# Transposing attention outputs and next rows' x in the load from DRAM, in a transformer block on 8 cores

**Trace summary.** How to read it: one execution, slowest core, us unless ns; L and a number is a source line. 1 busy time by engine, 2 the same in 40 slices (tenths; PEclk the granted TensorE clock), 3 DMA queues, 4 the chain that set the end, 5 groups by cost and what they waited for, 6 DMA issues and landing times.

```text
span 3445.0 us, 95779 instructions; the slowest of 8 cores (3403.1 to 3445.0 us)
## 1 busy us (share of the span) xinstructions
PE 3135.4 (91%) x39184; PEld 1978.0 (57%) x39184; DVE 1651.7 (48%) x2901; ACT 2331.7 (68%) x2672; POOL 372.9 (11%) x377
## 2 busy tenths in 40 slices
PE   5569899899998999999998999998999999999997
PEld 3334576457655457656655556755765545765763
DVE  5566534652366662573246574266125555146122
ACT  5557667775666776786566686677566677678664
POOL 1331001000122000100012200010002100000011
PEclk9889899999999999999999999999999999999998
DMA  8887747523454533432265533343236342242258
GB/s 219 187 140 157 163 128 142 136 90 94 123 108 107 144 95 119 135 106 87 92 139 108 144 108 102 114 132 103 87 102 120 69 119 77 76 108 69 68 111 135
DMA packets 205649, 401.50 MB, mean 117 GB/s; under 512 B 90672, under 2 KB 94960, under 8 KB 195056
## 3 DMA queue, kind: packets, MB, share of 16 engines
q1 hardware_dynamic: 183328, 306.18, 29.4%
q0 software_dynamic: 21904, 89.21, 16.6%
HBM read 300.06 MB, written 146.64 MB: 130 GB/s over the span
## 4 chain that ended last, share of the span: by engine, by line
PE 76%; DVE 12%; DMA 6%; issue 3%; ACT 2%; SPq 1%; POOL 0%; POOLq 0%; DVEq 0%; ACTq 0%
PE ps_f L850 14%; PE ps_s L865 13%; PE ps_v L881 12%; PE ps_f L790 11%; PE ps_f L841 11%; PE ps_f L801 7%; PE ps_f L833 6%; PE ps_t L812 1%; DVE junk L1061 1%; DVE h_sb L1082 1%; DVE gs L1087 1%; DVE junk L1060 1%; ACT attn L911 1%; DVE gy L1097 1%; DMA tok<-xnd 1%
## 5 line engine op out<-in xcount | busy, mean ns | idle before, releaser
L911 ACT ACTIVATE attn<-ps_s 128x1024 bf16<-128x1024 f32 x2048 | 1981.9, 1024 | 982.6 <-PE ps_s L865 982.4
L881 PEld LDWEIGHTS ps_v<-v_sb,attn 128*128 128x128 bf16 x16384 | 629.1, 98 | 245.5 <-issue 122.2
L881 PE MATMUL ps_v<-v_sb,attn 128*128 128x65 bf16 x16384 | 681.4, 195 | 86.4 <-DVE ostg L1174 73.8
L865 PE MATMUL ps_s<-q_sb,k_sb 64*128 64x512 bf16 x4096 | 643.7, 388 | 41.9 <-ACT attn L911 39.7
L850 PEld LDWEIGHTS ps_f<-w_sb,h_sb 128*128 128x128 bf16 x8192 | 465.2, 99 | 107.5 <-issue 107.3
L850 PE MATMUL ps_f<-w_sb,h_sb 128*128 128x128 bf16 x8192 | 506.9, 221 | 6.0 <-DVE h_sb L1082 5.5
L790 PE MATMUL ps_f<-xn_T,wq_sb 128*128 128x512 bf16 x1984 | 483.7, 388 | 28.4 <-DVE gy L1097 12.6
L841 PE MATMUL ps_f<-xng_T,w_sb 128*128 128x512 bf16 x2048 | 491.3, 384 | 13.0 <-DMA w_sb<-w1d 6.4
L790 PEld LDWEIGHTS ps_f<-xn_T,wq_sb 128*128 128x128 bf16 x1984 | 177.3, 99 | 315.5 <-issue 145.2
L841 PEld LDWEIGHTS ps_f<-xng_T,w_sb 128*128 128x128 bf16 x2048 | 182.1, 98 | 303.0 <-issue 122.3
L1165 DVE TENSOR_TENSOR y_sb<-ps_f,b_sb 128x512 f32<-128x512 f32 x64 | 44.3, 692 | 529.7 <-PE ps_f L850 529.7
(11 more groups left out here) (96 smaller groups left out, 1794.4 us busy)
## 6 DMA issues: line engine op xcount, KB each, us to landing
w_sb<-w1d SPq DMA_DIRECT2D x256, 256.0 KB, 3.0
w_sb<-w2d SPq DMA_DIRECT2D x64, 1024.0 KB, 5.3
out<-ost POOLq DMA_DIRECT2D x64, 512.0 KB, 6.2
xst<-x SPq DMA_DIRECT2D x48, 512.0 KB, 5.2
out<-xst SPq DMA_DIRECT2D x48, 512.0 KB, 4.3
wq_sb<-wqkvd SPq DMA_DIRECT2D x92, 256.0 KB, 3.3
tok<-od SPq DMA_DIRECT2D x64, 256.0 KB, 3.7
od<-ostg SPq DMA_DIRECT2D x126, 128.0 KB, 3.4
```

Source lines behind the costliest of these rows:

```text
L865: mm = eng.matmul(ps_s[i][:, par * 512:(par + 1) * 512], k_sb[64 * par:64 * par + 64, p % 2, kt * 128:(kt + 1) * 128], q_sb[64 * par:64 * ...
L881: mm = eng.matmul(ps_v[:, par, q * 65:(q + 1) * 65], attn[:, g % 2, i, par, q * 128:(q + 1) * 128], v_sb[:, p % 2, kt, par, 0:65], start=( ...
L911: eng.activation(attn[:, g % 2, i].rearrange("p a q -> p (a q)"), ps_s[i][:, :], AF.Exp, scale=0.125)._wait_ge(*SCORE.at((g, i))).then_inc ...
```

**Old kernel.**

- time, median of 3 runs: 3444.46 us
- lowest and highest: 3435.92, 3822.24 us
- time of the profiled execution: 3446.88 us
- its span, slowest core (the 8 cores: 3403.1 to 3445.0): 3445.0 us
- VectorE busy in the span: 1651.7 us (48%)
- weight loads of TensorE, beside the matmuls: 1978.0 us (57%)
- mean granted TensorE clock, slowest core: 0.962
- bytes moved by DMA, mean rate: 401.50 MB, 117 GB/s

**Reference program.**

```python
xn = layernorm(x)
# attention: 16 heads of 64, no mask
q, k, v = (xn @ w.T + b for w, b in (...))
attn = softmax(q @ k.T / 8)                  # per head
a = (attn @ v) @ wo.T + bo
# feed-forward on the better half of the tokens
scores = xn @ w_router
top_scores, top_idx = top_k(scores, 1024)    # per sequence
sel = xn[top_idx]
y = gelu(sel @ W1 + b1) @ W2 + b2            # 1024 -> 4096 -> 1024
f = xn;  f[top_idx] += sigmoid(top_scores) * y
out = x + a + f
```

**Modification.** The tiles `ot` (all sequences) and `xt` (sequences 1 to 3) are no longer units of TensorE. SyncE issues `dma_start_transpose` from `od` straight into `oT`, one per tile, now with four slots, and from `xnd` straight into `xn_T`, one per 512 tokens. Gathered tiles (`gt`) and `xt` of sequence 0 stay on TensorE. In the last 32 steps of a sequence the first 4 steps take no projection units, and an output tile is ready for projection a step later than before.

```diff
-COST = {..., "ot": 2, "gt": 2, "xt": 2, "fl": 0, "p7": 1, "o7": 1}
+OTSLOTS = 4
+COST = {..., "gt": 2, "xt": 2, "fl": 0, "p7": 1, "o7": 1}
 def first_projections(r):
-    units = [("xt", r, t) for t in range(8)]
-    for n in range(4):
-        units += [("q", r, 0, n), ("k", r, 0, n), ("v", r, 0, n)]
-        if n < 2:
-            units += [("xt", r, t) for t in range(4 * n + 8, 4 * n + 12)]
-    return units
+    return [(w, r, 0, n) for n in range(4) for w in ("q", "k", "v")]
 def out_projection(r, tiles):
...
+    return [("o", r, mt, n) for mt in tiles for n in range(2)]
 def ready(self, unit):
-        if kind in ("ot", "o"):
-            return self.rows_stored(r, unit[2]) + (5 if r == self.R - 1 else 3)
+        if kind == "o":
+            return self.rows_stored(r, unit[2]) + (6 if r == self.R - 1 else 4)
 def place_row(self, r):
-            whole = 12 * 8 + (32 if l // 32 == 7 else 0)
+            whole = 12 * 8
-                elif part and (behind or not able):
+                elif part and (l // 32 < 7 or l % 32 >= 4) and (behind or not able):
 def loads(self):
+        for n, (_, r, mt, _) in enumerate(self.out_tiles):
+            s = max(self.rows_stored(r, mt) + 1, step["f2", r, 1, 7, 3])
+            if n >= OTSLOTS:
+                s = max(s, step[("o",) + self.out_tiles[n - OTSLOTS][1:3] + (1,)])
+            put(sp, s, "outs", n)
+        for r in range(1, R):
+            for n in range(4):
+                put(sp, max(step["v", r - 1, PAIRS - 1, 3], self.ln_step(r, 4 * n + 3) + 5), "xt", r, n)
 # SyncE
-            if kind == "tok":
...
-                eng.dma_start(out=tok[:, n % TOKSLOTS, :], in_=src[u[2] * 128:(u[2] + 1) * 128, :]).then_inc(...)
+            if kind == "outs":
+                n = t[1]
+                _, r, mt, _ = plan.out_tiles[n]
+                eng.wait_ge(*OSTG[mt // 4 % 2].at(plan.rows_stored(r, mt) // STEPS - 1))
+                eng.wait_ge(*FILL.at(("f2", r, 1, 7, 3)))
+                if n >= OTSLOTS:
+                    eng.wait_ge(*FILL.at(("o",) + plan.out_tiles[n - OTSLOTS][1:3] + (1,)))
+                eng.dma_start_transpose(out=oT[:, n % OTSLOTS], in_=od[r % 2][mt * 128:(mt + 1) * 128, :]).then_inc(...)
+            elif kind == "xt":
+                r, n = t[1], t[2]
+                eng.wait_ge(*FILL.at(("v", r - 1, PAIRS - 1, 3)))
+                for k in range(2):
+                    eng.wait_ge(*XNST[k].at((r, 4 * n + 2 + k)))
+                eng.dma_start_transpose(out=xn_T[:, :, n * 512:(n + 1) * 512], in_=xnd[r % 2][n * 512:(n + 1) * 512, :]).then_inc(*XTL[n].up(r, 16))
 # TensorE: q, k, v of pair 0 wait for XTL[n], o for its OUTS; the units "ot" are gone
 # ScalarE
-            elif u[0] == "ot":
-                eng.activation(oT[:, mt % 2], ps_t[turn % 2][:, :, :], AF.Identity)...
 # VectorE
-            elif kind == "xt":
-                v(eng.tensor_copy(xn_T[:, :, t * 128:(t + 1) * 128], ps_t[turn % 2][:, :, :]), out)
```

More of the change, by code:

```diff
@@ L50 @@
 TOKSLOTS = 3
+OTSLOTS = 4
 WQSLOTS = 4
 RING = 4
-COST = {"q": 8, "k": 8, "v": 8, "o": 8, "f1": 8, "f2": 8, "ot": 2, "gt": 2, "xt": 2, "fl": 0, "p7": 1, "o7": 1}
+COST = {"q": 8, "k": 8, "v": 8, "o": 8, "f1": 8, "f2": 8, "gt": 2, "xt": 2, "fl": 0, "p7": 1, "o7": 1}
 def row_projections(r, p):
@@ L215, in banks @@
                 self.turns.append(u)
-        self.token_tiles = [u for u in self.order if u[0] in ("ot", "gt", "xt")]
+        self.token_tiles = [u for u in self.order if u[0] == "gt"]
+        self.out_tiles = [u for u in self.order if u[0] == "o" and u[3] == 0]
+        self.out_index = {u[1:3]: n for n, u in enumerate(self.out_tiles)}
         self.token_index = {u: n for n, u in enumerate(self.token_tiles)}
@@ L236, in loads @@
         for n, u in enumerate(self.token_tiles):
[L237 to L245, removed]
+            s = step[self.token_tiles[n - TOKSLOTS]] if n >= TOKSLOTS else 0
+            put(pool, max(s, self.rank_step(u[1], 15) + 6), "gather", n)
+        for n, (_, r, mt, _) in enumerate(self.out_tiles):
[6 more added lines that the diff above has]
+                put(sp, max(step["v", r - 1, PAIRS - 1, 3], self.ln_step(r, 4 * n + 3) + 5), "xt", r, n)
         for r in range(R):
@@ L322, in loads @@
         rank = {"pow": 0, "gather": 1, "scatter": 1, "oadd": 2, "oadd7": 3, "comb": 3, "cvw1": 4, "cvwq": 4, "cvw2": 4, "cvwo": 4, "base": 5,
-                "tok": 0, "w1": 1, "w2": 1, "wq": 1, "bv": 1, "wo": 1, "bo": 1, "x": 2, "ostage": 3, "scst": 2, "scld": 2, "combld": 2, "xnst": 4, "basest": 4}
+                "outs": 0, "xt": 0, "w1": 1, "w2": 1, "wq": 1, "bv": 1, "wo": 1, "bo": 1, "x": 2, "ostage": 3, "scst": 2, "scld": 2, "combld": 2, "xnst": 4, "basest": 4}
         for tasks in sp + pool:
@@ L401, in _write_program @@
     BASE0, XN0 = signals("BASE0", 2), signal("XN0")
-    TOK, GATH = signals("TOK", TOKSLOTS), signals("GATH", TOKSLOTS)
+    GATH, OUTS, XTL = signals("GATH", TOKSLOTS), signals("OUTS", OTSLOTS), signals("XTL", 4)
     WQ0, WQL, BVL = signals("WQ0", WQSLOTS), signals("WQL", WQSLOTS), signals("BVL", 2)
@@ L460, in _write_program @@
         bo_sb = es.enter_context(nc.sbuf_tensor("bo_sb", [128, D], F32))
-        oT = es.enter_context(nc.sbuf_tensor("oT", [128, 2, DT, 128], BF16))
+        oT = es.enter_context(nc.sbuf_tensor("oT", [128, OTSLOTS, DT, 128], BF16))
         ost = es.enter_context(nc.sbuf_tensor("ost", [128, 2, D], F32))
@@ L526, in emptied @@
         u = plan.turns[turn]
-        if u[0] == "ot" or u[0] == "xt" and u[1] == 0:
+        if u[0] == "xt":
             return ACT.at(("out of bank", turn))
@@ L544, in task @@
             kind = t[0]
-            if kind == "tok":
+            if kind == "outs":
                 n = t[1]
[L547 to L555, removed]
+                _, r, mt, _ = plan.out_tiles[n]
[3 more added lines that the diff above has]
+                    eng.wait_ge(*FILL.at(("o",) + plan.out_tiles[n - OTSLOTS][1:3] + (1,)))
+                eng.dma_start_transpose(out=oT[:, n % OTSLOTS], in_=od[r % 2][mt * 128:(mt + 1) * 128, :]).then_inc(*OUTS[n % OTSLOTS].up(n, 16))
+            elif kind == "xt":
[4 more added lines that the diff above has]
+                eng.dma_start_transpose(out=xn_T[:, :, n * 512:(n + 1) * 512], in_=xnd[r % 2][n * 512:(n + 1) * 512, :]).then_inc(*XTL[n].up(r, 16))
             elif kind == "w1":
@@ L615, in task @@
                 if r > 1 and p == 0 and c < 2:
-                    eng.wait_ge(*FILL.at(("ot", r - 2, ST - 1)))
+                    eng.wait_ge(*OUTS[plan.out_index[r - 2, ST - 1] % OTSLOTS].at(plan.out_index[r - 2, ST - 1]))
                 eng.dma_start(out=od[r % 2, c * 512:(c + 1) * 512, p * 128:(p + 1) * 128].rearrange("(q p) d -> p q d", p=128), in_=ostg[:, b % 2]).then_inc(*OSTG[b % 2].up(b, 16))
@@ L697, in task @@
                 eng.wait_ge(*VEC.at(("index", r)))
-                eng.wait_ge(*FILL.at(plan.token_tiles[n - TOKSLOTS]))
+                if n >= TOKSLOTS:
+                    eng.wait_ge(*FILL.at(plan.token_tiles[n - TOKSLOTS]))
                 if r == 0:
@@ L773, in bank_free, with x_there @@
                 eng.wait_ge(*emptied(plan.turn[u] - 2))
+        def x_there(r, n):
+            if r == 0:
+                eng.wait_ge(*ACT.at(("xnT", 0, 4 * n + 3)))
+            else:
+                eng.wait_ge(*XTL[n].at(r))
         def unit(u):
@@ L785, in unit @@
                 if p == 0:
-                    eng.wait_ge(*(ACT if r == 0 else VEC).at(("xnT", r, 4 * n + 3)))
+                    x_there(r, n)
                 if n == 0:
@@ L801, in unit @@
                         mm = eng.matmul(bank[:, i * 128:(i + 1) * 128], xn_T[:, k, kt * 128:(kt + 1) * 128], wq_sb[:, w % WQSLOTS, k, :], start=(k == 0), stop=(k == DT - 1))
[L802 to L806, removed]
-                else:
-                    eng.wait_ge(*(GATH if kind == "gt" else TOK)[n % TOKSLOTS].at(n))
+            elif kind in ("xt", "gt"):
+                if kind == "xt":
+                    eng.wait_ge(*ACT.at(("xn0", u[2])))
+                    src = xn0[:, u[2], :]
+                else:
+                    n = plan.token_index[u]
+                    eng.wait_ge(*GATH[n % TOKSLOTS].at(n))
                     src = tok[:, n % TOKSLOTS, :]
@@ L827, in unit @@
                 _, r, mt, n = u
+                at = plan.out_index[r, mt]
                 if n == 0:
                     eng.wait_ge(*WOL.at(r))
-                    eng.wait_ge(*ACT.at(("oT", r, mt)))
+                    eng.wait_ge(*OUTS[at % OTSLOTS].at(at))
                 heads = heads_of(u)
                 for k in range(heads):
-                    mm = eng.matmul(bank[:, :], oT[:, mt % 2, k, :], wo_sb[:, k, n * 512:(n + 1) * 512], start=(k == 0), stop=(k == heads - 1))
+                    mm = eng.matmul(bank[:, :], oT[:, at % OTSLOTS, k, :], wo_sb[:, k, n * 512:(n + 1) * 512], start=(k == 0), stop=(k == heads - 1))
             elif kind == "f1":
@@ L1102, in tiles_o @@
```

(8 more changed lines are left out.)

**Effect.** Change in run time: -0.67%.

The changed kernel takes 3417.93 us (median of 4 runs, 3413.86 to 3419.26), the kernel before 3440.80 us; the ratio is 0.9933, 95% interval 0.9913 to 0.9952. It is faster by about 23 us (17 to 30), where 63 were forecast.

What follows compares the result with a forecast made beforehand. TensorE was taken to bound the kernel, busy 3135.4 of 3445.0 us. Sum: 3444 - 72 (transposes) - 15 (x waits) + 9 (x loads) + 15 (stores and last sequence) = 3381 us, range 3330 to 3490.

Steps and rivals of the forecast that it cites:

- 896 transposes leave TensorE, worth 72 us: TensorE's transposes of loaded tiles: taking out 896 of 1152, at 0.081 us each, shortens the kernel by 72 us.
- Waits for x tiles save 15 us: TensorE ahead of the transposes: of 19.6 us idle waiting for loads of x, 15 us counted as saved.
- x's transposing loads cost about 3 us in each of three sequences: Next sequence's x loads: 1 MB transposes of 11 to 16 us against 13 us available, costing about 3 us each time.
- The rival: x loads: 1 MB transpose takes 42 us, TensorE waits some 60 us per sequence, 3540 us; slower by over 2%: 0.23.
- Four output tiles are held ahead: Output projection's transposing loads: one tile used about every 10 us, so twice 3.7 us landing is hidden; nothing counted.
- 15 us for the stores of attention's outputs: SyncE's queue: these stores wait behind transposing loads, their two buffers already behind 73.8 us of waits; 15 us with last sequence.

**Why the prediction was wrong.**

The prediction was 3381 us, 3330 to 3490; measured were 3418 us, 23 us faster than before (3441 us) and not 63. The range held the time; the gain was about a third of that forecast.

- *896 transposes leave TensorE, worth 72 us, and the time follows since TensorE bounds the kernel.* The size was right: their row went from 93.0 us (1152 transposes) to 25.0 us (256), 68 us.
- *Waits for x tiles save 15 us; x's transposing loads cost about 3 us in each of three sequences.* It was better than that. The row's 19.6 us of waiting for x tiles went, a 1 MB transpose landed in 9.4 us, and TensorE waited for none of the twelve. With x alone moved to the DMA the kernel took 3376.63 us, ratio 0.983 (0.980 to 0.986): that half carries the whole gain. The rival, a 1 MB transpose of 42 us, did not occur; by the prediction's own terms it comes to 3552 us and not 3540.
- *Four output tiles are held ahead and one is used about every 10 us, so even twice the plain landing time of 3.7 us is hidden.* This is the step that failed: it put the outputs' transposing loads at nothing. For the steady course it holds, as TensorE waited only 3.5 us in all for output tiles. But at the start none is held ahead, because the four slots lie in the feed-forward's space. The four transposes are issued together when the feed-forward ends, take 7.97 us of SyncE's time at the first such end, and stand ahead of the bias of the output projection and of the scores. The bias load landed 13.6 us after issue (6.7 us with x alone moved); VectorE waited 76.5 us for it in four places, and TensorE 64.3 us for VectorE's bias add, against 5.9 us before. With the outputs alone moved to the DMA the kernel took 3466.80 us, ratio 1.008 (1.005 to 1.011): TensorE's saving of about 39 us (512 transposes at 0.076 us, the 68 us over 896) was more than given back.
- *15 us for the stores of attention's outputs, which queue behind the transposing loads, and for the last sequence.* A wait of that size came, but not by that way. TensorE's waits for VectorE ahead of the attention products rose from 73.8 to 87.7 us, 14 us. VectorE, however, never waited for a store of the attention outputs, before or after, so the 73.8 us were not a sign of full buffers. With x alone moved the wait was 67.6 us, and with the output tiles loaded plainly 88.1 us. So the rise belongs to the outputs' half, and not to its transposing. That the size fits is luck.

The main cause of the small gain is the 64 transposing loads of the attention outputs, which are issued from the end of each feed-forward on, the first four of a sequence ahead of the bias and the scores. X alone gives a ratio of 0.983 (58 us faster), and with the outputs added it is 0.9933. With TensorE's 39 us, that half loses some 74 us (an estimate from these ratios, 35 and 39). Two parts of the loss were measured:

- *The transposing itself.* With those 64 loads made plain, in the same places of the queue, the ratio went from 0.9933 to 0.9828, 36 us of the 3440 (the intervals lie at least 15 us apart). That is about half of the loss: the ratio is then that of x alone, and the 39 us are still not gained.
- *The place and the order.* With the bias load put ahead of the four tiles the wait for it went (64.3 to 8.4 us) but 28.8 us came back through VectorE, which now waited for the scores, and the slowest core gained 6 us, the median of the eight cores 21. With bias and scores both ahead the ratio was 0.9887 (0.986 to 0.991), about 16 us. With the tiles loaded ahead of the feed-forward's end it was 0.9889 (0.984 to 0.994), 15 us on the slowest core with intervals that overlap, and 31 us on the median core, where plain loads gave 36 as well. In these last two kernels the wait moved to the accumulating stores of the output tiles: VectorE waited 98.3 and 86.0 us for them, 7.4 us in the kernel before. A first theory, that the order alone was at fault and that at least 33 us would come back, fell with the two changes of order.

A third part was not tested. The output projection's units follow each other more closely, after a stall and with no transposes of output tiles between them: the first eight bias adds of the first sequence took 35 us both in the changed kernel and in that with plain loads, 42 us before and 41 us with x alone moved. VectorE's long waits for the accumulating stores may come from this rather than from slow stores, which landed in 5.8 us in the median (6.2 before). No run changed the two buffers of the stores or the spacing.

Which of the parts is the largest is not shown, nor that they add up: neither early tiles nor the mended order was tried together with plain loads. On the slowest core the stretch was nearly full before the change too: in the 40 us after the first two feed-forwards its DMA engines were busy for shares of 0.88 and 0.80, against 0.47 from 400 to 800 us. That this fullness is what makes the next load late is argued and not shown, as no run lightened the stretch. What in a transposing load costs the 36 us is open as well: its issue (1.24 us against 0.32) and its packets (58368 more in the whole run) changed together, and no run parts them.

**What to carry to other kernels.**

Before a load is moved to the DMA's transpose, look at the stretch in which it will be issued and not at the average: what stands behind it in the same queue, how full the DMA engines are there (a share of 0.88 here, against 0.47 from 400 to 800 us), and from when its destination is free, as a slot that shares space with a large tile can't be filled ahead. Measure the halves of such a change apart; here x alone gave 1.7% and the outputs alone cost 0.8%. A stall on one late load is no promise of its own length: here mending it handed the wait to the next load, and then to the stores.

**What the runs showed of the hardware.**

- SyncE took 1.24 us to issue a transposing load of 256 KB and 5.58 us for one of 1 MB, in the medians of the changed kernel, and 0.32 us for a plain load. Single ones of 256 KB took up to 9.5 us, up to 13.1 and 13.2 us in the two kernels that issued the bias load first, and at most 2.5 us in the one that issued a sequence's first three tiles ahead of the feed-forward's end. They landed in 4.6 and 9.4 us, where the plain tile of the same place landed in 3.5 us and a plain 1 MB load, of other data and at other places, in 5.3 us. These are the views of one line in the changed kernel, and in that with plain tiles (ns min, median, max):

```profile
L545 SPq DMA_TRANSPOSE oT<-od x64: 1231/1239/9543, 892.0 to 3359.7; - x64
```
```profile
L551 SPq DMA_TRANSPOSE xn_T<-xnd x12: 4639/5584/6872, 785.2 to 2436.5; - x12
```
```profile
L545 SPq DMA_DIRECT2D oT<-od x64: 319/320/1305, 895.0 to 3324.9; - x64
```

- The Trainium skill, page "Advanced Engine Details and Errata", section "X-Bar Transpose (TRN2)", states: "TRN2 transpose DMAs are as fast as regular DMAs". By this case's trace they are not: 1 MB in 9.4 us is 112 GB/s, against 198 GB/s for the plain load's 5.3 us, a 256 KB tile in the same place landed in 4.6 us against 3.5, and the kernel with plain tiles was 1% faster. The measurement decides.
- The transposing loads moved the same bytes in smaller packets: 306633 packets in the run against 248265 with the 64 tiles loaded plainly, both over 401.4 MB. In the same 40 us of the same core, DMA engines busy for a share of 0.88 moved 171 GB/s with them, and 205 GB/s at 0.84 with plain tiles.
- After a stall of 16.1 us eight matmuls of the output projection took 3.57 us, and 1.90 us further on; the mean granted clock of that 40 us stretch was 0.79 of full speed.
